# Two-layer Mamba and expert block on eight cores: decays of the second layer in PSUM, carries on ScalarE, small layer norm operations on GpSimd, new orders

## The diff under test

The first layer uses `u` and `b_rep` for the last time in its fourth chunk. From then on `da1`, the ring of the second layer's decays, lies in these four PSUM banks, with 4 slots instead of 3, and the tile in SBUF is gone; its first uses wait until the first layer has read the banks. The copies `carry0` and `carry1` move from VectorE to ScalarE, and the two small operations `var_eps` of each layer norm chunk from VectorE to GpSimd. `PLANNED` has new lists for all engines, now as ranks, and `BANKS` is new; `KEEP_WARM` is empty. In the new order `constants_rest` stands on GpSimd ahead of the first `rstd`, and the load of `first` ahead of that of `x`.

```diff
-DP0, DP1 = 6, 3
+DP0, DP1 = 6, 4
...
-            for engine, names in (("dve", "stats aggr var_eps"), ("pool", "rstd shift"), ("act", "norm hT"), ("pe", "xnT")):
+            for engine, names in (("dve", "stats aggr"), ("pool", "var_eps rstd shift"), ("act", "norm hT"), ("pe", "xnT")):
...
-    each("dve", "carry0", (N0 - 1) * PC0 // 2)
+    each("act", "carry0", (N0 - 1) * PC0 // 2)
...
-    each("dve", "carry1", (N1 - 1) * PH // 2)
+    each("act", "carry1", (N1 - 1) * PH // 2)
...
-KEEP_WARM = (0, 0, 0, 0, 0, 0, 1, 0, 0, 0, 0, 0, 0, 0, 0, 1, 15, 0, 0, 0, 0, 2, 6, 0, 0, 0, 0, 0, 0, 0, 2, 1, 0,
...
+KEEP_WARM = ()
...
-        da1 = sb("da1", [P, DP1, 2, CW])
...
+        def da1(q):
+
+            return b_rep[:, q % DP1] if q % DP1 < IP else u[:, q % DP1 - IP]
...
+            def var_eps_(pos, c):
+                v = tiles_of(*((A1, E1) if pos == 3 else (A0, E0)), c)
+                pool.wait_ge(s_aggr[pos], c + 1)
+                pool.tensor_scalar(var_eps[:, pos, v], mean_var[:, pos, v, 1], EPS, None, ALU.add).then_inc(s_vareps[pos], 1)
+                pool.tensor_scalar(neg_mean[:, pos, v], mean_var[:, pos, v, 0], -1.0, None, ALU.mult
+                                  ).then_inc(s_vareps[pos], 1)
...
                 if i == 0:
+                    if q < IP:
+                        act.wait_ge(s_u0, PC0 * (N0 - 1) + H0 * KPH * (q + 1))
+                    elif q < DP1:
+                        act.wait_ge(s_scan0, NP0 - DP1 + q + 1)
 
                     wait(act, s_scan1, q - DP1 + 1)
                 s = 2 * ip + i
-                ins = act.activation(da1[:, q % DP1, i, 0:n], steps_rep1(c)[:, n * k:n * k + n], ACT.Exp,
+                ins = act.activation(da1(q)[:, i, 0:n], steps_rep1(c)[:, n * k:n * k + n], ACT.Exp,
...
+            def carry0_(j):
+                p, n = 2 * j, E0[2 * j // PC0]
+                act.wait_ge(s_scan0, p + 2)
+                act.copy(carry0[:, p % PC0:p % PC0 + 2, :], h[:, p % HP:p % HP + 2, :, n - 1]).then_inc(s_carry0, 1)
+
+            def carry1_(j):
+                q, n = 2 * j, E1[2 * j // PH]
+                act.wait_ge(s_scan1, q + 2)
+                act.copy(carry1[:, q % PH:q % PH + 2, :], sums1[:, q % SP1:q % SP1 + 2, :, n - 1]
+                                ).then_inc(s_carry1, 1)
...
-            def carry0_(j):
-                p, n = 2 * j, E0[2 * j // PC0]
-                dve.wait_ge(s_scan0, p + 2)
-                dve.tensor_copy(carry0[:, p % PC0:p % PC0 + 2, :], h[:, p % HP:p % HP + 2, :, n - 1]).then_inc(s_carry0, 1)
...
-                ins = dve.tensor_tensor_scan(sums1[:, q % SP1, i, 0:n], da1[:, q % DP1, i, 0:n], u1[:, q % UP, i, 0:n],
+                ins = dve.tensor_tensor_scan(sums1[:, q % SP1, i, 0:n], da1(q)[:, i, 0:n], u1[:, q % UP, i, 0:n],
                                              carry1[:, ring, i:i + 1] if c else 0.0, ALU.mult, ALU.add)
```

More of the change, by code:

```diff
@@ L162 @@
     "sp": {
-        "load": (0, 4, 9, 14, 18, 22, 27, 32, 42, 47),
[10 rows of a table removed]
-        "store": (1987, 2174, 2286, 2349, 2385),
+        "load": (1, 0, 2, 4, 3, 8, 9, 5, 6, 7),
[10 rows of a table added]
+        "store": (69, 71, 72, 73, 74),
     },
@@ L177 @@
         "constants": (0,),
[L178 to L186, removed]
[10 rows of a table removed]
+        "constants_rest": (1,),
+        "w_conv0": (5,),
@@ L197 @@
+        "diag_d": (6,),
+        "fold_out0": (19,),
+        "fold_moe0": (20,),
+        "w_conv1": (7,),
+        "fold_blk1": (18,),
+        "var_eps": (2, 8, 12, 13, 41, 63, 92, 114, 58, 82, 104, 129, 139, 142, 146, 166, 169),
+        "rstd": (3, 9, 14, 16, 42, 64, 94, 115, 59, 83, 105, 130, 140, 144, 148, 167, 170),
+        "shift": (4, 11, 15, 17, 43, 65, 95, 116, 60, 84, 106, 131, 143, 145, 149, 168, 171),
[8 rows of a table added]
     },
     "act": {
-        "silu_c": (42,),
-        "neg_a": (65,),
-        "low_rank": (172,),
@@ L202 @@
-        "norm": (44, 137, 144, 155, 617, 896, 1198, 1492, 1023, 1313, 1514, 1749, 1555, 1859, 1934, 2148, 2200),
[15 rows of a table removed]
[L218 to L224, removed]
@@ L225 @@
-        "cmat": (1159, 1502, 1712, 1924, 1992),
[7 rows of a table removed]
+        "silu_c": (0,),
+        "neg_a": (3,),
+        "low_rank": (6,),
+        "norm": (1, 11, 12, 15, 87, 142, 210, 251, 136, 188, 232, 290, 316, 318, 329, 369, 373),
[17 rows of a table added]
+        "silu_h": (95, 106, 112, 118, 120, 160, 162, 168, 171, 173, 217, 218, 225, 230, 231, 259, 260,
+            271, 273, 280),
+        "xz1": (140, 197, 237, 302, 303),
+        "abs1": (156, 203, 241, 306, 325),
+        "softexp1": (157, 207, 242, 308, 326),
+        "softln1": (158, 208, 243, 309, 327),
@@ L233 @@
+        "xdbl1": (144, 204, 247, 307, 315),
+        "cmat": (143, 200, 264, 314, 322),
[8 rows of a table added]
     },
     "dve": {
[L235 to L248, removed]
[13 rows of a table removed]
-        "split": (811, 818, 831, 836, 1134, 1137, 1142, 1146, 1335, 1340, 1345, 1352, 1569, 1572, 1575, 1578),
[16 rows of a table removed]
-        "route": (672, 682, 690, 695, 700, 729, 734, 741, 746, 751, 762, 773, 777, 785, 792, 797, 801, 806, 968,
[9 rows of a table removed]
+        "mods_a": (2,),
@@ new lines @@
+        "mods_b": (11,),
+        "neg_a": (3,),
+        "gates": (12,),
+        "stats": (0, 4, 6, 9, 72, 154, 247, 323, 146, 222, 304, 380, 400, 403, 447, 515, 547),
+        "aggr": (1, 5, 8, 10, 73, 155, 248, 324, 147, 224, 305, 381, 401, 405, 449, 516, 548),
+        "dt0": (7, 37, 64, 149),
+        "ygate0": (68, 150, 239, 319),
+        "residual0": (71, 153, 246, 322),
+        "shared": (132, 216, 299, 375),
+        "hws": (135, 217, 301, 376),
+        "residual_moe0": (145, 221, 303, 378),
@@ L289 @@
+        "product": (13, 14, 17, 20, 23, 26, 29, 32, 35, 39, 42, 45, 48, 51, 54, 57, 60, 63, 67, 74, 77,
[11 rows of a table added]
+        "split": (99, 100, 101, 102, 185, 186, 187, 188, 275, 276, 277, 278, 350, 351, 352, 353),
[13 rows of a table added]
+        "route": (81, 82, 83, 84, 85, 86, 87, 88, 89, 90, 91, 92, 93, 94, 95, 96, 97, 98, 167, 168, 169,
[8 rows of a table added]
     },
     "pe": {
[L291 to L294, removed]
-        "low_rank": (126,),
-        "xnT": (61, 151, 154, 259, 643, 925, 1212, 1502, 1032, 1323, 1526, 1767, 1566, 1898, 1945, 2158, 2212),
@@ L297 @@
-        "xs0": (74, 95, 182, 219, 407, 435, 622, 645),
-        "zs0": (251, 261, 475, 787),
-        "xdbl0": (139, 270, 483, 697),
-        "dtpre0": (157, 286, 501, 721),
-        "out0": (553, 833, 1129, 1446),
-        "combT0": (850, 1149, 1360, 1584),
-        "spread_b": (174, 242, 466, 519, 677, 764, 959, 1069),
-        "sums0": (381, 456, 492, 531, 604, 668, 738, 804, 936, 967, 1040, 1099, 1239, 1279, 1361, 1426),
-        "h1": (685, 712, 864, 888, 907, 977, 985, 1165, 1175, 1203, 1262, 1270, 1373, 1395, 1417, 1514, 1528,
-            1596, 1628, 1661),
@@ L307 @@
-        "cb": (860, 862, 885, 905, 924, 1161, 1173, 1192, 1214, 1229, 1371, 1385, 1415, 1435, 1455, 1594, 1607,
-            1656, 1669, 1680),
-        "second0": (877, 896, 915, 927, 954, 1184, 1194, 1216, 1231, 1257, 1387, 1406, 1437, 1456, 1473, 1619,
-            1636, 1671, 1682, 1691),
-        "xz1": (1049, 1343, 1549, 1783, 1800),
-        "dtpre1": (1089, 1464, 1576, 1823, 1885),
-        "xdbl1": (1093, 1482, 1585, 1863, 1900),
-        "cmat": (1095, 1487, 1695, 1911, 1943),
-        "out1": (1522, 1774, 1889, 2092, 2162),
@@ L316 @@
-        "combT1": (1818, 1997, 2174, 2254, 2328),
-        "bias1": (1918, 2022, 2186, 2264, 2335),
-        "sums1": (1477, 1505, 1715, 1757, 1809, 1871, 2008, 2065, 2119, 2143),
-        "expert1": (1926, 1934, 2031, 2048, 2075, 2125, 2194, 2214, 2223, 2231, 2268, 2280, 2289, 2297, 2337,
-            2346),
-        "logits": (667, 958, 1224, 1513, 1589, 1909, 1978, 2171, 2222),
+        "warm_up": (0,),
+        "mods_a": (1,),
+        "mods_b": (11,),
+        "gate_rows": (12,),
+        "low_rank": (6,),
@@ new lines @@
+        "xnT": (2, 13, 14, 21, 36, 68, 99, 127, 63, 91, 119, 148, 160, 163, 176, 188, 195),
+        "xs0": (4, 5, 15, 16, 18, 19, 24, 27),
+        "zs0": (3, 17, 22, 28),
+        "xdbl0": (7, 20, 30, 42),
+        "dtpre0": (8, 23, 31, 59),
+        "out0": (35, 62, 97, 123),
+        "combT0": (41, 72, 103, 131),
+        "spread_b": (9, 10, 26, 33, 43, 60, 76, 90),
+        "sums0": (25, 29, 32, 34, 39, 48, 55, 61, 70, 81, 88, 93, 98, 107, 118, 121),
+        "h1": (38, 40, 45, 49, 52, 71, 74, 79, 82, 85, 101, 102, 106, 111, 114, 129, 130, 137, 139,
+            143),
@@ new lines @@
+        "cb": (44, 47, 51, 54, 56, 73, 75, 80, 84, 87, 104, 105, 110, 113, 116, 132, 133, 138, 140,
+            144),
+        "second0": (46, 50, 53, 57, 58, 77, 78, 83, 86, 89, 108, 109, 112, 115, 117, 135, 136, 141, 142,
+            147),
+        "xz1": (64, 92, 120, 150, 151),
+        "dtpre1": (67, 94, 122, 153, 154),
```

(35 more changed lines are left out.)

## The program it belongs to

```python
# layer 0, for x of (8, 1024, 128); 16 states, 256 inner channels
h = _layernorm(x) * (1 + ca) + sa
x = x + ga * mamba0(h)          # per channel and state: step below
h = _layernorm(x) * (1 + cb) + sb
x = x + gb * moe0(h)            # 8 experts, top 2, plus a shared one
# layer 1; 16 states, 128 channels
h = _layernorm(x) * (1 + ca) + sa
x = x + ga * mamba1(h)
h = _layernorm(x) * (1 + cb) + sb
x = x + gb * moe1(h)            # 8 experts, top 2

def step(h, inp):               # mamba0; mamba1 sums the states instead of using C_t
    x_t, dt_t, B_t, C_t = inp
    dA = jnp.exp(dt_t[..., None] * A)                       # the decay
    h = dA * h + dt_t[..., None] * B_t[:, None, :] * x_t[..., None]
    return (h, jnp.einsum('bds,bs->bd', h, C_t))
```

## Baseline

| | before |
|---|---|
| time, median of 3 runs | 354.64 us (351.77 to 358.4) |
| profiled execution, time | 351.0 us |
| its span on the slowest core (core 5) | 349.2 us |
| spans of the 8 cores | 341.2 to 349.2 us |
| VectorE busy | 290.8 us, 83% |
| TensorE busy | 257.8 us, 74% |
| ScalarE busy | 192.2 us, 55% |
| GpSimd busy | 169.1 us, 48% |
| mean granted TensorE clock, core 5 | 0.784 of full speed |

### Profiler output for the unedited kernel

The page is one execution under the profiler, slowest core; times in us unless marked ns, Lnnn a source line. Parts: engine busy times, 40 slices in busy tenths (PEclk is TensorE's granted clock), DMA queues, the critical chain, the costliest instruction groups (busy, mean ns, idle before and its releaser), DMA issues. The chain is left out here.

```text
span 349.2 us, 4747 instructions; the slowest of 8 cores (341.2 to 349.2 us)
## 1 busy us (share of the span) xinstructions
PE 257.8 (74%) x1366; PEld 171.3 (49%) x1366; DVE 290.8 (83%) x722; ACT 192.2 (55%) x393; POOL 169.1 (48%) x197
## 2 busy tenths in 40 slices
PE   6699996769789677956786598869165691865984
PEld 6476684336455447633674465748043461322532
DVE  1330069999999999999999999778999669997796
ACT  4226396477666757578487358784456472431300
POOL 2866127555764553465474464255754236552100
PEclk9565889756895579986799889988759698556799
DMA  6942554401630192000210000614100062000000
GB/s 145 281 105 66 179 180 159 150 4 60 200 103 4 23 267 74 3 0 0 78 33 0 0 2 1 186 44 140 59 1 0 32 198 98 0 2 0 17 16 23
DMA packets 12748, 25.58 MB, mean 73 GB/s; under 512 B 1673, under 2 KB 7473, under 8 KB 12594
## 3 DMA queue, kind: packets, MB, share of 16 engines
q1 hardware_dynamic: 12722, 25.28, 24.7%
HBM read 21.41 MB, written 3.87 MB: 72 GB/s over the span
## 5 line engine op out<-in xcount | busy, mean ns | idle before, releaser
L851 POOL TENSOR_TENSOR sums<-h,c_rep 128x512 f32<-128x512 f32 x64 | 80.9, 1270 | 72.6 <-DVE h L1184 66.4
L983 ACT ACTIVATE da<-dt_rep,pack_mix 128x256 f32<-128x256 f32 x128 | 57.1, 499 | 37.4 <-DVE h L1184 37.3
L1184 DVE TENSOR_TENSOR_SCAN h<-da,carry,u 128x256 f32<-128x256 f32 x96 | 67.3, 727 | 0.0
L1205 DVE TENSOR_TENSOR_SCAN sums<-da,carry,u 128x256 f32<-128x256 f32 (+1 forms) x64 | 52.0, 857 | 2.0 <-issue 1.9
L1169 DVE TENSOR_TENSOR u<-dtx_rep,b_rep 128x512 f32<-128x512 f32 x64 | 43.0, 676 | 8.6 <-DMA dtx_rep<-dtx 8.6
L1388 PE MATMUL mm<-ident 128*128 128x128 f32 x168 | 31.8, 335 | 18.5 <-DVE ddx L1157 5.2
L1388 PEld LDWEIGHTS mm<-ident 128*128 128x128 f32 x168 | 26.8, 235 | 26.9 <-DVE ddx L1157 6.0
L872 POOL TENSOR_TENSOR u<-rep 128x256 f32<-128x256 f32 (+1 forms) x24 | 23.4, 975 | 18.9 <-DVE sums L1205 18.9
L872 POOL TENSOR_TENSOR u<-dtx_rep,dt_rep 128x512 f32<-128x512 f32 x16 | 22.2, 1397 | 17.9 <-DVE sums L1205 12.0
L820 POOL TENSOR_TENSOR rstd<-var_eps,neg_half 128x2 f32<-128x2 f32 (+1 forms) x17 | 12.4, 730 | 35.1 <-DVE neg_mean L1144 35.1
L1529 PE MATMUL mm<-sums,state_sum 128*32 128x256 f32 x256 | 22.0, 473 | 9.3 <-POOL sums L851 9.2
(11 more groups left out here) (179 smaller groups left out, 503.7 us busy)
## 6 DMA issues: line engine op xcount, KB each, us to landing
dt_rep<-dt SPq DMA_DIRECT2D x8, 512.0 KB, 5.4
dtx_rep<-dtx SPq DMA_DIRECT2D x8, 512.0 KB, 5.8
c_rep<-rows SPq DMA_DIRECT2D x4, 512.0 KB, 4.4
dt_rep<-d SPq DMA_DIRECT2D x4, 512.0 KB, 6.3
pack_moe<-in_moe SPq DMA_DIRECT2D x1, 1216.0 KB, 8.7
dt<-dt SPq DMA_DIRECT2D x8, 128.0 KB, 2.1
dtx<-dtx SPq DMA_DIRECT2D x8, 128.0 KB, 4.3
rep<-d SPq DMA_DIRECT2D x4, 256.0 KB, 3.8
```

The lines of the kernel that those rows point to most:

```text
L851: pool.tensor_tensor(sums0[:, p % SP0, :, 0:n], h[:, p % HP, :, 0:n], v, ALU.mult).then_inc(s_hc, 1)
L983: ins = act.activation(da0[:, p % DP0, i, 0:n], dt_rep[:, c % 2, n * k:n * k + n], ACT.Exp, scale=a0[:, k, s:s + 1])
L1184: ins = dve.tensor_tensor_scan(h[:, p % HP, i, 0:n], da0[:, p % DP0, i, 0:n], u[:, p % UB, i, 0:n], carry0[:, ring, i:i + 1] if c else 0.0 ...
L1205: ins = dve.tensor_tensor_scan(sums1[:, q % SP1, i, 0:n], da1[:, q % DP1, i, 0:n], u1[:, q % UP, i, 0:n], carry1[:, ring, i:i + 1] if c el ...
```

## Measured

Change in run time: -4.0%.

| | before | after |
|---|---|---|
| time, median | 354.25 us of 4 runs (351.77 to 358.4) | 339.14 us of 4 runs (338.39 to 339.61) |
| ratio to before | | 0.960, 95% interval 0.9525 to 0.9674 |
| span of the profiled execution, slowest core | 349.2 us (core 5) | 337.7 us (core 1) |
| VectorE busy; span less busy | 290.8 us; 58.4 us | 261.1 us; 76.6 us |
| ScalarE busy; table loads | 192.2 us; 36 | 212.1 us; 48 |

The account below looks back on a forecast made before the run. The prediction took VectorE to bound the kernel from the first product to the last scan. Its sum was 354.64 - 20 (work off VectorE) - 4 (decays in PSUM) + 11 (given back), about 342 us, range 329 to 356.

Parts of the forecast that it names:

- VectorE bounds the layers: From the first product to the last scan VectorE sets the time, busy all of the 50.00 us from 100 to 150 us.
- 24.8 us of small operations leave VectorE, 20 of them on the path: Carries and small layer norm operations leave VectorE, 24.8 us in all, about 20 us of it in the stretch where it is full.
- The 13.5, 3.2, 5.4 and 2.7 us: Work leaving VectorE: first-layer carries 13.5 us, second-layer carries 3.2, the two small layer norm operations 5.4 and 2.7.
- Decays in PSUM give back a third of 12 us of disturbance, 4 us: Second-layer scans lose some 12 us to disturbance; reading their decays from PSUM may free a third, 4 us.
- 11 us come back through ScalarE's queue, the layer norm chain and a lower clock: 11 us given back for 40 more ScalarE copies, two GpSimd operations per layer norm chain, and a possibly lower granted clock.
- the two places: The first 50 us and the last 30 us, where a lower clock without the extra matmuls would cost time.
- a late carry: In ScalarE's queue, with 40 copies more, a late carry stops a scan; part of the 11 us given back.
- The way to the other side, new lists that hold VectorE up: New order and lower clock let TensorE hold VectorE up, the end stretching 25 us or more, to some 357 us; slower, chance 0.16.

## Review

### Why the prediction was right

The forecast was 342 us in a range of 329 to 356; measured were 339.14 us, and a gain of 4.0% where 3.6% was forecast. The main cause of the gain is the work and the stalls taken off VectorE, the busiest engine, by moving operands and tasks away from its accesses to SBUF that meet GpSimd's. The number that shows it: with the three moves alone, in the old lists and with the extra matmuls, the kernel took 341.9 us against 352.61, ratio 0.9668 (0.959 to 0.9747), of the 0.960 of the whole change. And in the finished kernel each of the two large parts is needed: with the decays back in SBUF it took 356.16 us, with the carries back on VectorE 354.5.

**VectorE bounds the layers: right.** Before, it was busy for all of the 50 us from 100 to 150 us. In the finished kernel, by the medians, 17.4 us more of VectorE's time (decays back in SBUF) cost 17.0 us, and 20.8 us more (carries back) cost 15.4.

**24.8 us of small operations leave VectorE, 20 of them on the path: right in the first number, and in the second too high for the kernel as a whole.** The 13.5, 3.2, 5.4 and 2.7 us are gone. But with the carries alone moved, in the old lists, the time fell by only about 6 us (346.03 us, ratio 0.9843) while VectorE's busy time fell by 13.0. The first layer's stretch, from its first scan to its last, fell by 10.2 us there, as the forecast has it, and the second layer's grew by 4.3, with up to 3.0 us of new waits for ScalarE's decays. In the whole change the first layer's stretch, in which the 24 costly carries lie, even grew from 157.8 to 169.5 us on the slowest core. Part of that is other work put there. Part is waits: in the 50 us from 100 VectorE idles for 4.36 us, and ScalarE has 12 table loads more than before (48 of 1283 ns instead of 36, 15.4 us more), because the new lists change more often between the exponentials and the silu (with the same moves in the old lists there are 38). ScalarE's idle time behind first-layer scans fell from 37.3 to 7.3 us. What share these loads have in the lost time was not tried.

**Decays in PSUM give back a third of 12 us of disturbance, 4 us: mis-sized.** The reading that the scans' mean of 857 ns over a median of 734 was disturbance was right, but all of it was the one thing that PSUM cures. The second layer's scans fell from 59.6 to 44.9 us, 14.7 us, and the longest from 1734 to 750 ns. Before, two scans begun beside a GpSimd operation took 2.18 us instead of 1.38, and a small operation of 16 elements with all operands in SBUF ended 0.02 us behind GpSimd's. With the decays back in SBUF in the finished kernel the longest scan took 1760 ns again.

**11 us come back through ScalarE's queue, the layer norm chain and a lower clock: about right as a sum, not in its parts.** VectorE's busy time fell by 29.7 us and the span by 11.5, so 18.2 us came back as idle time. The forecast had 28.8 us (24.8 and 4) less of busy time and 13 us less of time, which leaves some 16 us without effect. The clock did not take it: with the extra matmuls alone left out, the granted clock fell from about 0.79 to 0.73 on all cores and the ratio was 1.0032 (0.9989 to 1.0076); that was in the old lists, and in the new ones the extra matmuls were not tried. Nor did the two places lose much where a lower clock was to cost: the head up to the first scan became 3.4 us shorter and the tail after the last one 0.9 us longer. Of ScalarE's queue the forecast feared a late carry; in the finished kernel the slowest core shows no wait of VectorE for a carry. What came back through the layer norm chain was not tried. So the sum came near in part by luck, as terms erred in opposite ways. PSUM gave about 10 us more of VectorE's time than was counted, and the small operations of the experts' routing fell as well, from 45.1 to 31.4 us, which no term had (with the same moves in the old lists they took 45.8). Against that, neighbouring records overlap by some 0.07 us in the old order and less often in the new: all groups added up fell by 52.0 us, from 327.2 to 275.2, and the busy time by only 29.7.

**The way to the other side, new lists that hold VectorE up: it did not come about.** The other side did exist, though: with either part undone in the new lists the kernel was slightly slower than before (ratios 1.012 and 1.0049). A part's worth depends on the lists. The decays in PSUM are worth 4.9 us in the old lists, where ScalarE stands 9.62 us in front of a bank that is not yet free and VectorE then 6.35 us for the experts' weights, which TensorE spreads late because ScalarE stood, and 17.0 us in the new ones. The carries are worth about 6 and 15.4 us. By these runs the new lists bring little by themselves (2.4 us, within the intervals). In the layers they even cost some 4 us (265.0 against 260.9 with the same moves in the old lists); what the profiled executions show them to give is an even start, with the first scan at 43.9 to 44.5 us on every core instead of 42.8 to 52.2. The forecast had no term for the start.

### What to carry to other kernels

Where VectorE is full and GpSimd streams from SBUF at the same time, look at the longest of a group beside its median: a group whose longest exceeds its median by up to the length of a GpSimd operation, and whose long ones end with one, is likely stalled. Here putting one operand of the scans in PSUM, and the copies on ScalarE, removed the stall. The smaller the operation, the larger the share: a copy of four elements cost as much as a scan (734 ns in the median) where the event that releases it also releases GpSimd. And price a part with its order: when a buffer moves to banks that come free late, every task behind its first writer waits too, so that writer has to move in the list.

### What the runs showed of the hardware that was not expected

- A `carry` copy of 4 elements per partition took 143 ns at its shortest and 1240 at its longest on VectorE, in the finished kernel with the carries put back; on ScalarE it took 178 to 198 ns, also beside GpSimd's operations (one starts at 109.19 us, within GpSimd's from 109.03 to 110.30). The Trainium skill, page SBUF — State Buffer, section Who interferes with whom, has it that PE and ACT never wait on anyone; the copies on ScalarE agree.
- A scan whose decay lies in PSUM did not stall, though its other tensor and its output lie in SBUF: 751 ns at the longest of 64, against 1734 to 1760 with the decay in SBUF. GpSimd gains as well: its 128x512 product beside these scans took 1397 ns in the mean before and 1295 after, 1433 with the decays back in SBUF.
- In the whole change the mean granted clock of the cores fell from 0.773-0.796 to 0.729-0.762, and the 128x512 matmuls of the second layer's experts went from 794 to 926 ns, in a kernel that became faster.
- In the head of the kernel before, with TensorE busy for the whole stretch from 20 to 40 us on every core, the five cores granted 0.57 to 0.66 there reached their first scan at 46.9 to 47.9 us and the three granted 0.83 at 42.5 to 43.1. In the kernel after all cores reach it within 0.6 us of each other, at 0.74 to 0.79 in the first 40 us.
